# A selective scan with a mixture-of-experts layer: the product of gate and up units on DVE in seven of 34 steps

**Trace summary.** The page is one execution under the profiler, slowest core; times in us unless marked ns, Lnnn a source line. Parts: engine busy times, 40 slices in busy tenths (PEclk is TensorE's granted clock), DMA queues, the critical chain, the costliest instruction groups (busy, mean ns, idle before and its releaser), DMA issues.

```text
span 196.8 us, 2704 instructions
## 1 busy us (share of the span) xinstructions
PE 182.4 (93%) x818; PEld 141.4 (72%) x818; DVE 174.5 (89%) x265; ACT 93.7 (48%) x155; POOL 164.4 (84%) x120
## 2 busy tenths in 40 slices
PE   7989999989999999995899999999998999988993
PEld 2337788766868888874686788887777888866882
DVE  1899999799889999878779899899898998999982
ACT  2499995631476674343133634343434344342310
POOL 1055899999669997799999999999999999999500
PEclk9999999999999999999999999999999999999999
DMA  6925933888928999899999986699999835886206
GB/s 180 334 91 155 393 124 108 196 176 201 218 74 178 236 281 222 283 290 293 231 232 245 254 225 212 141 272 282 230 220 200 224 112 139 202 197 126 40 6 207
DMA packets 18488, 39.52 MB, mean 201 GB/s; under 512 B 2217, under 2 KB 4586, under 8 KB 18474
## 3 DMA queue, kind: packets, MB, share of 16 engines
q1 hardware_dynamic: 14202, 25.73, 41.2%
q0 software_dynamic: 3728, 13.11, 35.0%
q10 hardware_dynamic: 544, 0.52, 0.8%
HBM read 24.80 MB, written 1.18 MB: 132 GB/s over the span
## 4 chain that ended last, share of the span: by engine, by line
PE 25%; POOL 22%; DMA 18%; DVE 16%; issue 12%; SPq 5%; ACT 0%; DVEq 0%; POOLq 0%
DMA hc<-hc 13%; PE ps L839 10%; POOL bx L361 9%; PE ps L883 7%; POOL hid L375 7%; DVE ps L693 6%; DMA bb<-rows 4%; DVE hc L704 3%; DVE qs L718 3%; POOL wg_l L342 2%; PE ps L820 2%; PE ps L810 2%; PE ps L891 2%; POOL hc L383 2%; DMA xt<-x 2%
## 5 line engine op out<-in xcount | busy, mean ns | idle before, releaser
L361 POOL TENSOR_TENSOR bx<-u,bb 128x1024 f32<-128x1024 f32 x31 | 92.3, 2978 | 1.6 <-issue 1.6
L693 DVE TENSOR_TENSOR_SCAN ps<-ps,bx 128x512 f32<-128x512 f32 x64 | 74.9, 1217 | 8.6 <-POOL bx L361 8.3
L883 PE MATMUL ps<-w_r,hid 128*128 128x256 f32 (+1 forms) x272 | 65.1, 382 | 7.3 <-POOL hid L375 7.3
L375 POOL TENSOR_TENSOR hid<-ag,qs 128x512 f32<-128x512 f32 (+1 forms) x33 | 61.3, 1858 | 3.8 <-DVE ag L724 3.6
L883 PEld LDWEIGHTS ps<-w_r,hid 128*128 128x128 f32 (+1 forms) x272 | 50.4, 189 | 19.2 <-issue 11.8
L839 PE MATMUL ps<-xh,wg_h 128*128 128x512 f32 x132 | 57.4, 435 | 1.2 <-DVE ag L724 1.0
L538 ACT ACTIVATE th<-ps 128x512 f32<-128x512 f32 (+1 forms) x34 | 20.3, 597 | 79.5 <-PE ps L839 79.4
L839 PE MATMUL ps<-xl,wg_h 128*128 128x512 f32 x132 | 52.1, 395 | 0.0
L839 PE MATMUL ps<-xh,wg_l 128*128 128x512 f32 x132 | 52.1, 395 | 0.0
L528 ACT ACTIVATE ps<-delta,A 128x512 f32<-128x512 f32 x64 | 41.8, 687 | 5.6 <-DVE hc L704 5.6
L704 DVE TENSOR_TENSOR hc<-ps,cc 128x512 f32<-128x512 f32 x64 | 40.6, 677 | 0.0
(11 more groups left out here) (75 smaller groups left out, 84.9 us busy)
## 6 DMA issues: line engine op xcount, KB each, us to landing
hc<-hc POOLq DMA_DIRECT2D x22, 512.0 KB, 6.8
bb<-rows SPq DMA_DIRECT2D x32, 256.0 KB, 5.3
cc<-rows SPq DMA_DIRECT2D x32, 256.0 KB, 4.9
w_r<-w SPq DMA_DIRECT2D x17, 384.0 KB, 6.0
hc<-soft POOLq DMA_DIRECT2D x2, 512.0 KB, 6.2
out<-xt SPq DMA_DIRECT2D x3, 256.0 KB, 2.2
xt<-x SPq DMA_DIRECT2D x1, 512.0 KB, 5.0
delta<-soft POOLq DMA_DIRECT2D x1, 512.0 KB, 7.3
```

The lines of the kernel that those rows point to most:

```text
L361: pool.tensor_tensor(bx[:, s % 2, :, :], u[:, :, tokens(b)], bs[:, None, :].to_broadcast([P, KC, L]), ALU.mult).then_inc(bx_ready, KC)
L375: pool.tensor_tensor(units(hid, k), units(ag, k), units(qs, k), ALU.mult).then_inc(hid_ready, 1)
L693: dve.tensor_tensor_scan(ps[:, DA + kc, :], ps[:, DA + kc, :], bx[:, s % 2, kc, :], 0.0, ALU.mult, ALU.add).then_inc(scanned, 1)
L883: last = pe.matmul(acc(b)[:, j, :], units(hid, k)[:, j * P:(j + 1) * P], w_r[0:rows_used, m % WS, 2 * KC * P:], start=first and j % 2 == 0 ...
```

**Starting point.**

| what | value |
|---|---|
| median of 3 runs | 199.13 us (198.97 to 199.23) |
| profiled execution | 198.98 us, its span 196.8 us |
| TensorE (PE) busy | 182.4 us, 93% |
| DVE busy | 174.5 us, 89% |
| POOL busy | 164.4 us, 84% |
| ScalarE (ACT) busy | 93.7 us, 48% |
| POOL's products hid, 33 | 61.3 us, mean 1858 ns |
| chain that ended last | PE 25%, POOL 22%, DMA 18%, DVE 16%, issue 12% |
| DVE idle for bx before a scan | 8.3 us |
| PE idle for hid before a down product | 7.3 us |

**Task.**

```python
# branch 1: selective scan, 16 states per channel
x_dbl = xn @ W_xproj.T                  # delta (64), B (16), C (16)
delta = softplus(delta @ W_dt.T + b_dt)
h     = exp(delta * A) * h + delta * B * xn      # over 512 tokens
y     = sum_n(h * C) + D * xn
# branch 2: 8 experts of 176 units, top 2, and a shared expert of 704 units
moe    = sum_e C[t, e] * ((silu(xn @ Wg[e]) * (xn @ Wu[e])) @ Wd[e])
shared = sigmoid(xn @ Wsg) * ((silu(xn @ Sg) * (xn @ Su)) @ Sd)
out    = x + y + moe + shared
```

**Patch.** In the steps k = 3, 12, 13, 16, 20, 24 and 28, silu writes the gated part over the gate units in their PSUM bank and not to ag. DVE then makes hid itself, right behind, from that bank and qs. The bank is released for the next gate (ag_ready) only by that product. POOL leaves out its product in these steps, and the waits count accordingly.

```diff
+HERE = (3, 12, 13, 16, 20, 24, 28)
+
+def hidden_by(k):
+    return sum(i not in HERE for i in range(k + 1))
...
+        ag_here = sem("ag_here")
...
-                hidden(k)
+                if k not in HERE:
+                    hidden(k)
...
                 if k >= 2:
-                    dve.wait_ge(hid_ready, k - 1)
+                    dve.wait_ge(hid_ready, hidden_by(k - 2))
+                if k - 2 in HERE:
+                    dve.wait_ge(ag_ready, k - 1)
                 dve.tensor_tensor(units(qs, k), up_rows(k), weight, ALU.mult).then_inc(q_ready, 1)
 
             def silu(k):
                 dve.wait_ge(th_ready, k + 1)
+                if k in HERE:
+                    dve.scalar_tensor_tensor(gate_rows(k), units(th, k), 1.0, gate_rows(k), ALU.add, ALU.mult)\
+                       .then_inc(ag_here, 1)
+                    hidden_here(k)
+                    return
                 if k >= 2:
-                    dve.wait_ge(hid_ready, k - 1)
+                    dve.wait_ge(hid_ready, hidden_by(k - 2))
                 dve.scalar_tensor_tensor(units(ag, k), units(th, k), 1.0, gate_rows(k), ALU.add, ALU.mult)\
                    .then_inc(ag_ready, 1)
+
+            def hidden_here(k):
+                dve.wait_ge(ag_here, HERE.index(k) + 1)
+                dve.wait_ge(q_ready, k + 1)
+                dve.wait_ge(down_done, k - 1)
+                dve.tensor_tensor(units(hid, k), gate_rows(k), units(qs, k), ALU.mult).then_inc(ag_ready, 1)
...
-                if k < NF - 1:
-                    pe.wait_ge(hid_ready, k + 1)
+                if k in HERE:
+                    pe.wait_ge(ag_ready, k + 1)
+                elif k < NF - 1:
+                    pe.wait_ge(hid_ready, hidden_by(k))
                 else:
                     pe.wait_ge(hid_last, 1)
```

**Estimate beforehand.** From step 12 to 28 three engines are nearly balanced, with POOL setting the pace in most steps. Terms 2.7 + 0.5 - 0.7 = 2.5 us less, rounded down to 2.3, gave 196.8 us, range 195.0 to 199.3.

**Effect.** The edit saved 1.7% of the run time.

The changed kernel takes 195.88 us (median, 195.63 to 196.04) beside 199.14 us for the kernel before: a ratio of 0.983, with a 95% interval of 0.9804 to 0.9857, or 3.26 us less. The profiled execution took 195.88 us, its span is 194.1 us (before: 198.98 and 196.8). So the spans show 2.7 us of the gain; the rest lies outside them or in the spread of single executions.

What follows compares the result with a forecast made beforehand.

Steps and rivals of the forecast that it cites:

- Step 3: Moving the product of step 3 from POOL to DVE should give about nothing.
- Steps 12 and 13: bx about 2.5 us earlier, 4.1 us of waits gone, DVE pays 1.4 us: about 2.7 us gained by step 16.
- the three waits named: DVE's scan waits for bx of 1.00 and 2.08 us and the next, 0.99 us: all claimed to go.
- Steps 16, 20 and 24: DVE's added 2.1 us meets later bx waits of 2.8 us, so about 0.5 us is gained.
- Step 28: DVE waits for the tanh, that is for TensorE; POOL does not limit, so the move costs 0.7 us.
- The 0.2 us taken off for waits that move to TensorE: The summed gain of 2.5 us was rounded down to 2.3 us for waits that move to TensorE.
- The way to the other side: Late B row DMA makes POOL's freed time idle; half of DVE's 4.9 us hidden: 201.6 us; chance of slower 0.12.

**Why the prediction was right.**

The forecast was 196.8 us, 2.3 us less, because POOL's queue sets the pace where the change acts; measured were 195.88 us, 3.26 us less. Way and mechanism hold. One term of the sum was put at nothing and was 0.9 us, another was 0.6 us too large; these two errors cancel in part, so the sum lies nearer to the measured time than its terms do, which is luck.

**The main cause is POOL's time.** The change takes a product from POOL, 1.25 us in its queue, in seven steps, so the drives bx come sooner and the scans on DVE hardly wait for them: 8.3 us of such waits before, 1.5 us after. When POOL was given an idle product of the same size in those steps, with DVE's product still the one used, the gain was gone: 199.85 us against 199.23 us for the kernel before, and the wait before one scan was 2.10 us again. That also rules out that hid reaching TensorE sooner in these steps makes the gain. TensorE's waits for POOL's own products fell as well, from 7.3 to 1.2 us; no run separates their share from that of bx.

**Step 3 was forecast to give about nothing, and gave 0.9 us.** This is the mis-sized term. With step 3 alone on DVE the kernel took 198.33 us (ratio 0.9942, 0.9923 to 0.9961). The reason was in the trace of before: two steps on, the scan waited 1.04 us for bx, and the next tanh wait, 0.64 us, also shrank to 0.26 us. Against that stood one product on DVE, which delayed the next scan by 0.5 us. No such row had been put beside the term; an unread term was set to zero.

**Steps 12 and 13 were forecast to gain 2.7 us; they gained 2.1 us.** Alone they gave 197.08 us, 2.15 us less than the kernel before. Two of the three waits named went (1.00 and 2.08 us). The third, forecast to go with them, stayed with 0.95 us of its 0.99. The forecast had bx come 2.5 us earlier and yet let 4.1 us of waits go, 2.7 us net of DVE's price. But a scan that waits for bx starts when bx comes, so it can gain no more than bx does: the drive for the scan of step 16 began 3.1 us earlier (94.21 instead of 97.30 us), and DVE, 3.0 us ahead by then, had to wait again. Of these 3.1 us the two products gave 2.5, as forecast, and 0.6 were left of the 1.0 us from step 3; the other 0.4 us went into a wait for a row of B, told below. (The forecast puts both products just before u; that of step 13 stands behind it, which does not change the sum.)

**Steps 16, 20 and 24 were forecast to gain 0.5 us.** In the traces the lead grows from 3.07 us at step 16 to 3.44 us at step 28, 0.4 us; no run moved these steps alone. Here DVE's price nearly eats POOL's relief: the waits for bx from step 18 to step 26 fall from 2.8 to 0.3 us, and three products on DVE cost 2.2 us.

**Step 28 was forecast to cost 0.7 us.** The traces show 0.5 to 0.6 us: the product comes on top of a wait for the tanh, but a small wait for bx three steps later goes. The times alone do not settle it: with only that step moved the ratio is 1.0019 (0.9996 to 1.0041).

**The 0.2 us taken off for waits that move to TensorE** are shown by no run. What the runs show is what DVE's price costs: with the product left out on both engines the kernel took 193.18 us, 5.9 us less than the kernel before and 2.7 us less than the changed kernel. So of the 8.8 us freed on POOL 5.9 us reach the time, and DVE's seven products, 7 x 0.73 = 5.1 us, take back only 2.7 of them. They count nearly whole between steps 16 and 28 (2.08 of 2.19 us) and from step 28 on (0.72 us), and not at all up to step 16, where the scan starts when bx comes, with or without DVE's products before it.

**The way to the other side**, that bx would be late because a row of the B matrix lands late, so that POOL's freed time becomes idle time, did come about at one place, on a small scale. Before the drive of state 11, which the scan of step 13 uses, POOL stood still for 1.61 us in the kernel before and 2.00 us in the changed kernel. Its row of B landed at 79.84 us and the drive began at 79.94 in the one, 79.18 and 79.33 us in the other. POOL had been 1.0 us ahead and left this drive 0.6 us ahead: 0.4 us were lost, not the several us that this way needed. From there to the scan of step 16 POOL has no gap, so the landing of this one row moves all that follows. In the eight traced executions the drive began anywhere from 79.15 to 81.31 us. In the latest, with only step 28 moved, it began 1.37 us after that of the kernel before, and step 28 then began 1.41 us later. So differences of some tenths between single executions say little.

**What to carry to other kernels.**

Where engines are close to balanced, work moved from one to another is worth the waits for the first engine that end within the next steps, less the price on the second; so go through every moved piece and read the wait one or two steps behind it, the early pieces too. A wait that goes can come back one step later if the relieved queue is still full, so count no more gain than the time by which the relieved engine's result comes earlier. And look for what that engine will wait for next: a transfer that does not come sooner takes back what was freed ahead of it. To tell which effect of a move makes the gain, give the relieved engine an idle piece of the same size.

**What the runs showed of the hardware.**

A product of 128x512 in fp32 took POOL 1.23 to 1.26 us of its queue (91.58 to 92.81 us for the idle product, 84.12 to 85.38 us for hid in the kernel before), and DVE 0.60 us when independent (85.37 to 85.97 us for qs), a factor of 2.1 between starts. The Trainium skill, in GPSIMD Engine Reference, section 3.1, states a ratio of 1.96 between the durations of a tensor_tensor add of 2048 fp32 elements; the trace's ratio is near it.

With one input in PSUM the product took DVE 0.69 us, about as long as from SBUF (0.68 us in the last step, on 64 rows). But the product, which waits for the instruction just before it, started 0.72 us after that one; with the product left out, the independent scan started 0.60 us after the same instruction (86.34 to 86.94 us). So waiting for its own engine's result cost about 0.12 us. It is not the only thing that gives such a distance: on 64 rows two instructions that do not wait for each other also start 0.72 us apart (178.32 and 179.04 us in the kernel before). The Trainium skill, in VectorE: DVE Perf Modes, section "The DRAIN you can't avoid", states of eight copies that a semaphore after each costs nothing extra. The trace agrees as far as raising one goes (the 0.60 us are behind instructions that raise one); waiting for the result just before did cost here.
